# An LSTM step on VectorE: the first half's o is summed together with the second half's g, i, f, and the second half's o stands ahead of the first half's h

## The chip, the cores and the metric

The kernel runs on one core of a Trainium2 chip. The metric is the device time of one execution in microseconds (us), median of several runs.

## What is computed

The input x (4 x 1024 x 512) goes through four residual layers: a masking one, an LSTM, a gated scan and a second LSTM. Only the two LSTMs are touched. Cut to them:

```python
def step(carry, xw_t):                 # 1024 steps, one after the other, batch 4, H = 512
    prev_h, prev_c = carry
    a = xw_t + prev_h @ Wh             # 4 x 2048
    i, f, o = sigmoid(a[:, :H]), sigmoid(a[:, H:2*H]), sigmoid(a[:, 2*H:3*H])
    g = tanh(a[:, 3*H:])
    next_c = f * prev_c + i * g
    next_h = o * tanh(next_c)
    return (next_h, next_c), next_h

x = x + masked(x, cond)
x = x + lstm(x, cond, L1_Wx, L1_Wh, L1_b)
x = x + gated_scan(x, cond, ...)
x = x + lstm(x, cond, L3_Wx, L3_Wh, L3_b)
```

## The kernel before

One function, `lstm`, makes both LSTMs; its tiles are named p_ in the first and q_ in the second. A loop of 128 rounds holds 8 steps, so one LSTM has 1024 steps and the kernel has 2048. All engines run programs written out by hand; each instruction stands in its engine's queue in the order of the code, and semaphores (`s["..."]`) tie the engines together.

The 512 hidden units are cut in two halves of 256: `first` (its tiles end in A) and `second` (B). In every step:

- TensorE multiplies the f16 weights by h, which is held in two f16 parts (high and low). The gates of the first half gather in bank PA, those of the second in PB. The 28 products that need only the first half's h come first, behind the wait on `h_a`: 16 for PA and 12 for PB. Then come the wait on `h_b`, 16 products for PA (signal `gates_a`) and 20 for PB (`gates_b`). After them TensorE adds products of x for the next steps.
- VectorE transposes the sums in blocks of 32 x 32 into GT (`transposed`, line 593), the gates g, i, f (128 x 192) and the gate o (128 x 64) apart. `both_parts` (line 598) adds the products of the two parts of h and writes the sum to PSUM: PREA and PREB. `multiply` (line 601) and `new_c` (line 604) make the new c, `whole_h` (line 611) the h in f32, `high_h` (line 614) and `low_h` (line 619) the two f16 parts for TensorE. `low_h` signals `h_a` or `h_b`.
- ScalarE takes the tanh of g, i, f (lines 492 and 499; the sigmoids of i and f are made from a tanh), the sigmoid of o (lines 495 and 502, into SIGOA and SIGOB), and the tanh of c (lines 497 and 504, into TCA and TCB).

So h goes once around the three engines in each step, and the next step's products wait for it. An instruction of VectorE that reads what VectorE wrote just before also waits on a semaphore (`tr_a`, `to_a`, `pr_a`, `hi_a` and the like).

Of the kernel before, what the change touches and what calls it, by code (L numbers as in the profile page):

```python
# [250 lines left out]
def lstm(nc, m, tag, x_all, weights, wh, b, wh_there, also_load=()):  # L251
# [6 lines left out]

    with ExitStack() as ctx:
        s = Sems(nc, ctx, tag, "bias biasd biasp exponent usual sxb xh xscaled xhi xw sq vmax root prep zero br0 ones amaxk amax amaxall cond dbl hi lo next "  # L260
                               "gates_a tr_a to_a pre_a preo_a g_a pr_a c_a tc_a hi_a h_a "
                               "gates_b tr_b to_b pre_b preo_b g_b pr_b c_b tc_b hi_b h_b xadd "
                               + " ".join(f"wh{k}" for k in range(wh_there, NC)))
        sbt = lambda n, shape, dt=F32: ctx.enter_context(nc.sbuf_tensor(tag + n, shape, dt))
# [1 line left out]
        M = NF * B  # L266
# [20 lines left out]
        class Half:  # L287


            def __init__(self, name, chunk):  # L290
                at = 0 if chunk == 0 else GA
                self.ks = range(chunk, chunk + NF)
                self.chunks = slice(chunk, chunk + NF)
                self.cols = slice(chunk * B, (chunk + NF) * B)
                self.banks = [pst(f"P{name}{i}") for i in range(2)]
                self.at, self.gif, self.o = at, (at, at + 3 * NF), (at + 3 * NF, at + 4 * NF)
                pre, state = pst("PRE" + name), sbt("GB" + name, [P, 6 * M])
                self.pre_gif, self.pre_o = pre[:, 0:3 * M], pre[:, 3 * M:4 * M]

                blocks = state[:].rearrange("p (n m) -> p n m", m=M)  # L300
                self.tanhs = state[:].rearrange("p (n two m) -> p n two m", two=2, m=M)[:, :, 0, :]
                self.i_f, self.g_c, self.c = self.tanhs[:, 1:3, :], blocks[:, 0:2, :], blocks[:, 1, :]
                self.products = sbt("PR" + name, [P, 2, M])[:]
                self.tanh_c = pst("TC" + name)[:, 0:M]
                self.sig_o = sbt("SIGO" + name, [P, M])

        first, second = Half("A", 0), Half("B", NF)
        wx_sb, stage, w16, wx16, junk = weights
        xt = x_all[:, 0:NC * XCOLS].rearrange("p (c n) -> p c n", c=NC)

# [148 lines left out]
        @block.scalar  # L459
        def _(act):  # L460
            for n in range(SUMS):
                piece = slice(n * T, (n + 1) * T)
                if n >= 8:
                    act.wait_ge(s["sq"], n - 7)
                nc.scalar.activation(junk[:, n % 8, :], x_all[:, piece], ACT.Square, accum_out=sums[:, n:n + 1]).then_inc(s["sq"], 1)
            act.wait_ge(s["amaxall"], 1)
            nc.scalar.activation(root[:], amaxall[:, 1:2], ACT.Sqrt).then_inc(s["root"], 1)
            act.wait_ge(s["prep"], PREP)
            act.wait_ge(s["sq"], SUMS)
            wh_arrived(act)  # L470
            for k in range(NC):
                act.wait_ge(s["dbl"], k + 1)
                for j in range(NJ):
                    last = nc.scalar.activation(w16[:, 0, k, j, :].rearrange("p (gc i) -> p gc i", i=Q),
                                                tile_cols(stage, k, j, 0, NG), ACT.Copy, scale=sch[:])
                last.then_inc(s["hi"], 1)
            for k in range(NC):
                act.wait_ge(s["dbl"], NC + k + 1)
                act.wait_ge(s["lo"], k + 1)
                act.wait_ge(s["cond"], k + 2)  # L480
                for j in range(NJ):
                    last = nc.scalar.activation(wx16[:, k, 0, j, :].rearrange("p (gc i) -> p gc i", i=Q),
                                                tile_cols(wx_sb, k, j, 0, NG), ACT.Copy, scale=sc[:])
                last.then_inc(s["hi"], 1)

            def steps(scale, half_scale):
                nc.scalar.activation(one_sig[:], m.eps[:], ACT.Sigmoid)
                with act.Fori(0, ROUNDS) as r:
                    for u in range(U):
                        now = act.snap(r * U + (u + 1))  # L490
                        act.wait_ge(s["pre_a"], now)
                        nc.scalar.activation(first.tanhs, first.pre_gif.rearrange("p (n m) -> p n m", n=3), ACT.Tanh,  # L492
                                             scale=half_scale).then_inc(s["g_a"], 1)
                        act.wait_ge(s["preo_a"], now)
                        nc.scalar.activation(first.sig_o[:], first.pre_o, ACT.Sigmoid, scale=scale)
                        act.wait_ge(s["c_a"], now)
                        nc.scalar.activation(first.tanh_c, first.c, ACT.Tanh, scale=0.5).then_inc(s["tc_a"], 1)
                        act.wait_ge(s["pre_b"], now)
                        nc.scalar.activation(second.tanhs, second.pre_gif.rearrange("p (n m) -> p n m", n=3), ACT.Tanh,
                                             scale=half_scale).then_inc(s["g_b"], 1)  # L500
                        act.wait_ge(s["preo_b"], now)
                        nc.scalar.activation(second.sig_o[:], second.pre_o, ACT.Sigmoid, scale=scale)
                        act.wait_ge(s["c_b"], now)
                        nc.scalar.activation(second.tanh_c, second.c, ACT.Tanh, scale=0.5).then_inc(s["tc_b"], 1)

            act.wait_ge(s["usual"], 1)
            usual = act.value_load(usual_i[0:1, 0:1], min_val=0, max_val=1)
            with act.If(usual != 0):
                steps(1.0 / (W_TOP * H_SCALE), 0.5 / (W_TOP * H_SCALE))
            with act.Else():  # L510
                steps(inv[:], half_inv[:])

        @block.vector
        def _(dve):
# [107 lines left out]
            with dve.Fori(0, ROUNDS) as r:  # L622
                for v in range(2):
                    for u in range(V):
                        now = dve.snap(r * U + (v * V + u + 1))
                        if u == 0:
                            dve.wait_ge(s["xadd"], dve.snap(r * 2 + (v + 1)))
                        dve.wait_ge(s["gates_a"], now)
                        transposed(first, v, first.gif).then_inc(s["tr_a"], 1)
                        transposed(first, v, first.o).then_inc(s["to_a"], 1)  # L630
                        dve.wait_ge(s["tr_a"], now)
                        both_parts(first.pre_gif, u, first.gif).then_inc(s["pre_a"], 1)
                        dve.wait_ge(s["gates_b"], now)
                        transposed(second, v, second.gif).then_inc(s["tr_b"], 1)
                        dve.wait_ge(s["g_a"], now)
                        multiply(first).then_inc(s["pr_a"], 1)
                        dve.wait_ge(s["to_a"], now)
                        both_parts(first.pre_o, u, first.o).then_inc(s["preo_a"], 1)
                        dve.wait_ge(s["pr_a"], now)
                        new_c(first).then_inc(s["c_a"], 1)  # L640
                        dve.wait_ge(s["tr_b"], now)
                        both_parts(second.pre_gif, u, second.gif).then_inc(s["pre_b"], 1)
                        transposed(second, v, second.o).then_inc(s["to_b"], 1)
                        dve.wait_ge(s["tc_a"], now)
                        whole_h(first, v, u)
                        high_h(first, u).then_inc(s["hi_a"], 1)
                        dve.wait_ge(s["g_b"], now)
                        multiply(second).then_inc(s["pr_b"], 1)
                        dve.wait_ge(s["to_b"], now)
                        both_parts(second.pre_o, u, second.o).then_inc(s["preo_b"], 1)  # L650
                        dve.wait_ge(s["hi_a"], now)
                        low_h(first, v, u).then_inc(s["h_a"], 1)
                        dve.wait_ge(s["pr_b"], now)
                        new_c(second).then_inc(s["c_b"], 1)
                        dve.wait_ge(s["tc_b"], now)
                        whole_h(second, v, u)
                        high_h(second, u).then_inc(s["hi_b"], 1)
                        dve.wait_ge(s["hi_b"], now)
                        low_h(second, v, u).then_inc(s["h_b"], 1)
# [261 lines left out]
```

## Time and profile before

| | before |
|---|---|
| runs, us | 7913.2, 7913.7, 7918.02; median 7913.7 |
| the profiled execution's own time, us | 7913.46 |
| its span, first to last instruction, us | 7911.4 |
| PE (TensorE products) busy | 5366.3 us, 68% |
| DVE (VectorE) busy | 5627.1 us, 71% |
| ACT (ScalarE) busy | 2281.7 us, 29% |
| POOL (GpSimd) busy | 842.9 us, 11% |

A busy time is the sum of an engine's instructions, which may overlap their neighbours' ends; it tells nothing of who waits for whom. The span is what the profiler saw on the core; the execution's own time is 2.1 us longer, for what lies around it.

### The profile page before, as it was taken

What the parts mean: (1) busy time and instruction counts of PE and PEld (TensorE: products, weight loads), DVE (VectorE), ACT (ScalarE), POOL (GpSimd) and SP (SyncE); (2) the same over time, 40 slices, a digit from 0 to 9 for tenths busy, and PEclk for the clock granted to TensorE, in tenths of its full rate; (3) what the DMA queues carried; (4) which work ended last, traced back from release to release, by engine and by line L of the source; (5) the groups of instructions that cost most, each with busy time, mean ns of one, the idle gap of its engine ahead of it and who ended that gap; (6) DMA issues with size and microseconds to landing.
All of it is one profiled execution on the core that took longest, in us unless ns stands there. A gap on an engine that the chain in (4) does not pass through costs nothing. (4 is left out here: it accounts for less than half of the span.)

```text
span 7911.4 us, 404450 instructions
## 1 busy us (share of the span) xinstructions
PE 5366.3 (68%) x169280; PEld 4157.3 (53%) x169280; DVE 5627.1 (71%) x37427; ACT 2281.7 (29%) x12741; POOL 842.9 (11%) x2143
## 2 busy tenths in 40 slices
PE   1566666666666666666983666666666666666666
PEld 1455555555555555555431555555555555555555
DVE  7777777777777777777678777777777777777776
ACT  4322222222222222222354222222222222222222
POOL 5100000000000000000013000000000000000000
PEclk5899999999999999999996999999999999999999
DMA  2000000000000000000001000000000000000001
GB/s 85 17 0 0 0 0 0 0 0 0 0 0 0 0 0 0 0 0 0 0 0 43 0 0 0 0 0 0 0 0 0 0 0 0 0 0 0 0 0 43
DMA packets 32261, 37.24 MB, mean 5 GB/s; under 512 B 6112, under 2 KB 22496, under 8 KB 32224
## 3 DMA queue, kind: packets, MB, share of 16 engines
q1 hardware_dynamic: 32224, 36.76, 1.4%
q8 instruction: 21, 0.34, 0.0%
q14 instruction: 16, 0.13, 0.0%
HBM read 28.34 MB, written 8.39 MB: 5 GB/s over the span
## 5 line engine op out<-in xcount | busy, mean ns | idle before, releaser
L404 PE MATMUL q_PA<-scratch,q_H 128*8 128x256 f16 (+1 forms) x32768 | 1255.2, 273 | 1071.8 <-DVE q_H L619 1071.8
L404 PE MATMUL p_PA<-scratch,p_H 128*8 128x256 f16 (+1 forms) x32768 | 1254.9, 273 | 1071.8 <-DVE p_H L619 1071.8
L404 PEld LDWEIGHTS q_PA<-scratch,q_H 128*8 128x8 f16 (+1 forms) x32768 | 649.7, 90 | 1494.2 <-DVE q_H L619 1359.7
L404 PEld LDWEIGHTS p_PA<-scratch,p_H 128*8 128x8 f16 (+1 forms) x32768 | 649.0, 90 | 1494.6 <-DVE p_H L619 1359.6
L404 PE MATMUL q_PB<-scratch,q_H 128*8 128x256 f16 (+1 forms) x32768 | 1249.7, 273 | 0.0
L404 PE MATMUL p_PB<-scratch,p_H 128*8 128x256 f16 (+1 forms) x32768 | 1249.4, 273 | 0.0
L593 DVE STREAM_TRANSPOSE q_GT<-q_PA 128x192 f32<-128x192 f32 (+1 forms) x2048 | 526.0, 295 | 747.7 <-PE q_PA L404 747.7
L593 DVE STREAM_TRANSPOSE p_GT<-p_PA 128x192 f32<-128x192 f32 (+1 forms) x2048 | 526.5, 295 | 746.7 <-PE p_PA L404 746.7
L404 PEld LDWEIGHTS q_PB<-scratch,q_H 128*8 128x8 f16 (+1 forms) x32768 | 834.5, 92 | 59.8
L404 PEld LDWEIGHTS p_PB<-scratch,p_H 128*8 128x8 f16 (+1 forms) x32768 | 833.5, 92 | 60.8
L492 ACT ACTIVATE q_GBA<-q_PREA 128x24 f32<-128x24 f32 x1024 | 194.7, 190 | 1900.9 <-DVE q_PREA L598 1900.9
L492 ACT ACTIVATE p_GBA<-p_PREA 128x24 f32<-128x24 f32 x1024 | 194.9, 190 | 1900.3 <-DVE p_PREA L598 1900.3
L593 DVE STREAM_TRANSPOSE q_GT<-q_PB 128x192 f32<-128x192 f32 (+1 forms) x2048 | 639.5, 312 | 0.0
L593 DVE STREAM_TRANSPOSE p_GT<-p_PB 128x192 f32<-128x192 f32 (+1 forms) x2048 | 639.4, 312 | 0.0
L384 POOL TENSOR_TENSOR xb<-xb,q_HH 128x64 f32 x256 | 81.9, 320 | 3172.4 <-DVE q_H L619 3172.4
L384 POOL TENSOR_TENSOR xa<-xa,p_HH 128x64 f32 x256 | 81.6, 319 | 3172.7 <-DVE p_H L619 3172.7
L736 PE MATMUL g_z<-xa,scratch 128*128 128x512 f32 x768 | 351.6, 619 | 45.4 <-DVE scratch L788 43.5
L598 DVE TENSOR_TENSOR p_PREB<-p_GT 128x24 f32<-128x24 f32 (+1 forms) x2048 | 361.7, 177 | 0.0
L598 DVE TENSOR_TENSOR q_PREB<-q_GT 128x24 f32<-128x24 f32 (+1 forms) x2048 | 361.5, 177 | 0.0
L619 DVE SCALAR_TENSOR_TENSOR p_H<-p_HH,p_H 128x8 f16<-128x8 f32 x2048 | 334.4, 163 | 35.4
L619 DVE SCALAR_TENSOR_TENSOR q_H<-q_HH,q_H 128x8 f16<-128x8 f32 x2048 | 334.2, 163 | 35.4
L598 DVE TENSOR_TENSOR q_PREA<-q_GT 128x24 f32<-128x24 f32 (+1 forms) x2048 | 359.3, 175 | 0.0
(220 smaller groups left out, 9390.6 us busy)
## 6 DMA issues: line engine op xcount, KB each, us to landing
scratch<-in_x_dram SPq DMA_DIRECT2D x8, 1024.0 KB, 5.4
out_dram<-xa SPq DMA_DIRECT2D x16, 512.0 KB, 6.1
xb<-in_L_cond_Wx_dram SPq DMA_DIRECT2D x8, 384.0 KB, 6.8
xb<-in_L_cond_Wh_dram SPq DMA_DIRECT2D x8, 384.0 KB, 6.7
xa<-in_L_cond_Wx_dram SPq DMA_DIRECT2D x8, 384.0 KB, 5.9
xa<-in_L_cond_Wh_dram SPq DMA_DIRECT2D x8, 384.0 KB, 6.1
xb<-in_L_cond_Wx_dram SPq DMA_DIRECT2D x8, 128.0 KB, 7.0
xb<-in_L_cond_Wh_dram SPq DMA_DIRECT2D x8, 128.0 KB, 6.8
```

The source lines that it names most:

```text
L384: nc.gpsimd.tensor_tensor(here, here, HH[:, v].rearrange("p u (c b) -> p c u b", b=B), ALU.add).then_inc(s["xadd"], 1)
L404: last = nc.tensor.matmul(half.banks[buf][Q * j:Q * j + rows, 0:GA * Q], H[:, u, k, 0:rows], w16[:, part, k, j, half_cols(half)], start=False,
L492: nc.scalar.activation(first.tanhs, first.pre_gif.rearrange("p (n m) -> p n m", n=3), ACT.Tanh, scale=half_scale).then_inc(s["g_a"], 1)
L593: return nc.vector.transpose(GT[:, lo:hi, :].rearrange("p g n -> p (g n)"), half.banks[v][:, (lo - half.at) * Q:(hi - half.at) * Q])
L598: return nc.vector.tensor_tensor(by_unit(dst), GT[:, lo:hi, at:at + B], GT[:, lo:hi, at + B:at + 2 * B], ALU.add)
L619: return nc.vector.scalar_tensor_tensor(nxt[:, :, B:2 * B], by_unit(HH[:, v, u, half.cols]), H_SCALE, nxt[:, :, 0:B], ALU.mult, ALU.subtract)
L736: last = nc.tensor.matmul(banks[w * 2 + n % 2][:], wt[:, w, k, c * P:(c + 1) * P], m.xa[:, k, blk * TBB:(blk + 1) * TBB], start=(k == 0), ...
```

## The change

The sum (`both_parts`) of the first half's o is no longer an operation of its own. GT holds the first half's o right in front of the second half's g, i, f, so one operation of 32 columns writes all four to PREB, and signals `pre_b`. The second half's o now goes to PREA; its transpose and its sum stand ahead of the first half's `whole_h`, where the sum stood behind the second half's `multiply`. The semaphores `to_a` and `preo_a` go; ScalarE's sigmoid of the first half's o waits on `pre_b`, and its tanh of the second half's g, i, f, which comes later in the same queue, has no wait of its own left.

```diff
--- before.py
+++ after.py
@@ -258,7 +258,7 @@
 
     with ExitStack() as ctx:
         s = Sems(nc, ctx, tag, "bias biasd biasp exponent usual sxb xh xscaled xhi xw sq vmax root prep zero br0 ones amaxk amax amaxall cond dbl hi lo next "
-                               "gates_a tr_a to_a pre_a preo_a g_a pr_a c_a tc_a hi_a h_a "
+                               "gates_a tr_a pre_a g_a pr_a c_a tc_a hi_a h_a "
                                "gates_b tr_b to_b pre_b preo_b g_b pr_b c_b tc_b hi_b h_b xadd "
                                + " ".join(f"wh{k}" for k in range(wh_there, NC)))
         sbt = lambda n, shape, dt=F32: ctx.enter_context(nc.sbuf_tensor(tag + n, shape, dt))
@@ -295,7 +295,9 @@
                 self.banks = [pst(f"P{name}{i}") for i in range(2)]
                 self.at, self.gif, self.o = at, (at, at + 3 * NF), (at + 3 * NF, at + 4 * NF)
                 pre, state = pst("PRE" + name), sbt("GB" + name, [P, 6 * M])
-                self.pre_gif, self.pre_o = pre[:, 0:3 * M], pre[:, 3 * M:4 * M]
+
+                self.pre_gif, self.pre_o = (pre[:, 0:3 * M], None) if chunk == 0 else (pre[:, M:4 * M], None)
+                self.pre = pre
 
                 blocks = state[:].rearrange("p (n m) -> p n m", m=M)
                 self.tanhs = state[:].rearrange("p (n two m) -> p n two m", two=2, m=M)[:, :, 0, :]
@@ -305,6 +307,9 @@
                 self.sig_o = sbt("SIGO" + name, [P, M])
 
         first, second = Half("A", 0), Half("B", NF)
+        assert first.o[1] == second.gif[0]
+        first.pre_o, pre_o_and_gif, o_and_gif = second.pre[:, 0:M], second.pre[:, 0:4 * M], (first.o[0], second.gif[1])
+        second.pre_o = first.pre[:, 3 * M:4 * M]
         wx_sb, stage, w16, wx16, junk = weights
         xt = x_all[:, 0:NC * XCOLS].rearrange("p (c n) -> p c n", c=NC)
 
@@ -491,11 +496,10 @@
                         act.wait_ge(s["pre_a"], now)
                         nc.scalar.activation(first.tanhs, first.pre_gif.rearrange("p (n m) -> p n m", n=3), ACT.Tanh,
                                              scale=half_scale).then_inc(s["g_a"], 1)
-                        act.wait_ge(s["preo_a"], now)
+                        act.wait_ge(s["pre_b"], now)
                         nc.scalar.activation(first.sig_o[:], first.pre_o, ACT.Sigmoid, scale=scale)
                         act.wait_ge(s["c_a"], now)
                         nc.scalar.activation(first.tanh_c, first.c, ACT.Tanh, scale=0.5).then_inc(s["tc_a"], 1)
-                        act.wait_ge(s["pre_b"], now)
                         nc.scalar.activation(second.tanhs, second.pre_gif.rearrange("p (n m) -> p n m", n=3), ACT.Tanh,
                                              scale=half_scale).then_inc(s["g_b"], 1)
                         act.wait_ge(s["preo_b"], now)
@@ -627,27 +631,25 @@
                             dve.wait_ge(s["xadd"], dve.snap(r * 2 + (v + 1)))
                         dve.wait_ge(s["gates_a"], now)
                         transposed(first, v, first.gif).then_inc(s["tr_a"], 1)
-                        transposed(first, v, first.o).then_inc(s["to_a"], 1)
+                        transposed(first, v, first.o)
                         dve.wait_ge(s["tr_a"], now)
                         both_parts(first.pre_gif, u, first.gif).then_inc(s["pre_a"], 1)
                         dve.wait_ge(s["gates_b"], now)
                         transposed(second, v, second.gif).then_inc(s["tr_b"], 1)
                         dve.wait_ge(s["g_a"], now)
                         multiply(first).then_inc(s["pr_a"], 1)
-                        dve.wait_ge(s["to_a"], now)
-                        both_parts(first.pre_o, u, first.o).then_inc(s["preo_a"], 1)
+                        dve.wait_ge(s["tr_b"], now)
+                        both_parts(pre_o_and_gif, u, o_and_gif).then_inc(s["pre_b"], 1)
                         dve.wait_ge(s["pr_a"], now)
                         new_c(first).then_inc(s["c_a"], 1)
-                        dve.wait_ge(s["tr_b"], now)
-                        both_parts(second.pre_gif, u, second.gif).then_inc(s["pre_b"], 1)
                         transposed(second, v, second.o).then_inc(s["to_b"], 1)
+                        dve.wait_ge(s["to_b"], now)
+                        both_parts(second.pre_o, u, second.o).then_inc(s["preo_b"], 1)
                         dve.wait_ge(s["tc_a"], now)
                         whole_h(first, v, u)
                         high_h(first, u).then_inc(s["hi_a"], 1)
                         dve.wait_ge(s["g_b"], now)
                         multiply(second).then_inc(s["pr_b"], 1)
-                        dve.wait_ge(s["to_b"], now)
-                        both_parts(second.pre_o, u, second.o).then_inc(s["preo_b"], 1)
                         dve.wait_ge(s["hi_a"], now)
                         low_h(first, v, u).then_inc(s["h_a"], 1)
                         dve.wait_ge(s["pr_b"], now)
```

VectorE's queue in one step, from the first half's `multiply` to the second half's `new_c`. PRA and PRB are the products i*g and f*c, GBA and GBB hold the gates and c, HH is the f32 h, H the f16 parts. Before:

```order
L601 SCALAR_TENSOR_TENSOR p_PRA<-p_GBA 128x16 [waits p_g_a]
L598 TENSOR_TENSOR p_PREA<-p_GT 128x8 [waits p_to_a]
L604 SCALAR_TENSOR_TENSOR p_GBA<-p_PRA 128x8 [waits p_pr_a]
L598 TENSOR_TENSOR p_PREB<-p_GT 128x24 [waits p_tr_b]
L593 STREAM_TRANSPOSE p_GT<-p_PB 128x64
L611 TENSOR_TENSOR p_HH<-p_SIGOA,p_TCA 128x8 [waits p_tc_a]
L614 SCALAR_TENSOR_TENSOR p_H<-p_SIGOA,p_TCA 128x2x4
L601 SCALAR_TENSOR_TENSOR p_PRB<-p_GBB 128x16 [waits p_g_b]
L598 TENSOR_TENSOR p_PREB<-p_GT 128x8 [waits p_to_b]
L619 SCALAR_TENSOR_TENSOR p_H<-p_HH,p_H 128x2x4 [waits p_hi_a]
L604 SCALAR_TENSOR_TENSOR p_GBB<-p_PRB 128x8 [waits p_pr_b]
```

After the change:

```order
L605 SCALAR_TENSOR_TENSOR p_PRA<-p_GBA 128x16 [waits p_g_a]
L602 TENSOR_TENSOR p_PREB<-p_GT 128x32 [waits p_tr_b]
L608 SCALAR_TENSOR_TENSOR p_GBA<-p_PRA 128x8 [waits p_pr_a]
L597 STREAM_TRANSPOSE p_GT<-p_PB 128x64
L602 TENSOR_TENSOR p_PREA<-p_GT 128x8 [waits p_to_b]
L615 TENSOR_TENSOR p_HH<-p_SIGOA,p_TCA 128x8 [waits p_tc_a]
L618 SCALAR_TENSOR_TENSOR p_H<-p_SIGOA,p_TCA 128x2x4
L605 SCALAR_TENSOR_TENSOR p_PRB<-p_GBB 128x16 [waits p_g_b]
L623 SCALAR_TENSOR_TENSOR p_H<-p_HH,p_H 128x2x4 [waits p_hi_a]
L608 SCALAR_TENSOR_TENSOR p_GBB<-p_PRB 128x8 [waits p_pr_b]
```

Eleven instructions are ten now. The sum of 8 columns behind the first `multiply` is gone and the one of 32 columns stands in its place, ahead of `new_c`; the sum of the second half's o moved from behind the second `multiply` to ahead of the first half's `whole_h` (L611 before, L615 now), and stands right behind the transpose that it reads.

ScalarE's queue in one step, the same tiles. Before:

```order
L492 ACTIVATE p_GBA<-p_PREA 128x3x8 [waits p_pre_a]
L495 ACTIVATE p_SIGOA<-p_PREA 128x8 [waits p_preo_a]
L497 ACTIVATE p_TCA<-p_GBA 128x8 [waits p_c_a]
L499 ACTIVATE p_GBB<-p_PREB 128x3x8 [waits p_pre_b]
L502 ACTIVATE p_SIGOB<-p_PREB 128x8 [waits p_preo_b]
L504 ACTIVATE p_TCB<-p_GBB 128x8 [waits p_c_b]
```

After the change:

```order
L497 ACTIVATE p_GBA<-p_PREA 128x3x8 [waits p_pre_a]
L500 ACTIVATE p_SIGOA<-p_PREB 128x8 [waits p_pre_b]
L502 ACTIVATE p_TCA<-p_GBA 128x8 [waits p_c_a]
L503 ACTIVATE p_GBB<-p_PREB 128x3x8
L506 ACTIVATE p_SIGOB<-p_PREA 128x8 [waits p_preo_b]
L508 ACTIVATE p_TCB<-p_GBB 128x8 [waits p_c_b]
```

The order is the same; the second row waits for the sum of 32 columns now, and the fourth for nothing.

## Rows read from the trace of the kernel before

**Rows 1.** The page: span, and busy time, share and instructions of PE.
```profile
span 7911.4 us, 404450 instructions
...
PE 5366.3 (68%) x169280; PEld 4157.3 (53%) x169280; DVE 5627.1 (71%) x37427; ACT 2281.7 (29%) x12741; POOL 842.9 (11%) x2143
```

**Rows 2.** The page's costliest groups: count, busy, mean ns of one, idle before and its releaser.
```profile
L404 PE MATMUL q_PA<-scratch,q_H 128*8 128x256 f16 (+1 forms) x32768 | 1255.2, 273 | 1071.8 <-DVE q_H L619 1071.8
...
L492 ACT ACTIVATE q_GBA<-q_PREA 128x24 f32<-128x24 f32 x1024 | 194.7, 190 | 1900.9 <-DVE q_PREA L598 1900.9
L492 ACT ACTIVATE p_GBA<-p_PREA 128x24 f32<-128x24 f32 x1024 | 194.9, 190 | 1900.3 <-DVE p_PREA L598 1900.3
```

**Rows 3.** Timeline of one step: start us, length us, engine, line, operation, [idle before <-releaser].
```profile
3008.92 0.18 DVE L601 SCALAR_TENSOR_TENSOR p_PRA<-p_GBA 128x16 f32<-128x16 f32 x1
3009.01 0.17 DVE L598 TENSOR_TENSOR p_PREA<-p_GT 128x8 f32<-128x8 f32 x1
3009.13 0.17 DVE L604 SCALAR_TENSOR_TENSOR p_GBA<-p_PRA 128x8 f32<-128x8 f32 x1
3009.21 0.18 ACT L495 ACTIVATE p_SIGOA<-p_PREA 128x8 f32<-128x8 f32 x1 [0.33 <-DVE p_PREA L598]
3009.21 0.18 DVE L598 TENSOR_TENSOR p_PREB<-p_GT 128x24 f32<-128x24 f32 x1
3009.31 0.24 DVE L593 STREAM_TRANSPOSE p_GT<-p_PB 128x64 f32<-128x64 f32 x1
3009.33 0.18 ACT L497 ACTIVATE p_TCA<-p_GBA 128x8 f32<-128x8 f32 x1
3009.44 0.18 ACT L499 ACTIVATE p_GBB<-p_PREB 128x24 f32<-128x24 f32 x1
3009.54 0.16 DVE L611 TENSOR_TENSOR p_HH<-p_SIGOA,p_TCA 128x8 f32<-128x8 f32 x1
3009.62 0.15 DVE L614 SCALAR_TENSOR_TENSOR p_H<-p_SIGOA,p_TCA 128x8 f16<-128x8 f32 x1
3009.69 0.17 DVE L601 SCALAR_TENSOR_TENSOR p_PRB<-p_GBB 128x16 f32<-128x16 f32 x1
3009.78 0.17 DVE L598 TENSOR_TENSOR p_PREB<-p_GT 128x8 f32<-128x8 f32 x1
3009.86 0.16 DVE L619 SCALAR_TENSOR_TENSOR p_H<-p_HH,p_H 128x8 f16<-128x8 f32 x1
3009.93 0.16 DVE L604 SCALAR_TENSOR_TENSOR p_GBB<-p_PRB 128x8 f32<-128x8 f32 x1
3009.98 0.18 ACT L502 ACTIVATE p_SIGOB<-p_PREB 128x8 f32<-128x8 f32 x1 [0.36 <-DVE p_PREB L598]
...
3010.07 0.62 PE L404 MATMUL p_PA<-scratch,p_H 128*24 128x256 f16 x16 [1.09 <-DVE p_H L619]
3010.13 0.18 ACT L504 ACTIVATE p_TCB<-p_GBB 128x8 f32<-128x8 f32 x1
3010.34 0.16 DVE L611 TENSOR_TENSOR p_HH<-p_SIGOB,p_TCB 128x8 f32<-128x8 f32 x1 [0.25 <-ACT p_TCB L504]
...
3010.42 0.16 DVE L614 SCALAR_TENSOR_TENSOR p_H<-p_SIGOB,p_TCB 128x8 f16<-128x8 f32 x1
...
3010.61 0.17 DVE L619 SCALAR_TENSOR_TENSOR p_H<-p_HH,p_H 128x8 f16<-128x8 f32 x1
...
3010.84 0.61 PE L404 MATMUL p_PA<-scratch,p_H 128*24 128x256 f16 x16
...
3011.50 0.51 DVE L593 STREAM_TRANSPOSE p_GT<-p_PA 128x192 f32<-128x192 f32 x2 [0.73 <-PE p_PA L404]
```

**Rows 4.** Groups by shape from 3000 to 3800 us: busy us, mean ns of one, idle before.
```profile
L593 DVE STREAM_TRANSPOSE p_GT<-p_PB 128x64 f32<-128x64 f32 x229 | 55.7, 243 | 0.0
...
L598 DVE TENSOR_TENSOR p_PREB<-p_GT 128x24 f32<-128x24 f32 x229 | 42.2, 184 | 0.0
...
L598 DVE TENSOR_TENSOR p_PREB<-p_GT 128x8 f32<-128x8 f32 x229 | 38.7, 169 | 0.0
```

## The prediction, made before the changed kernel had run

> **What bounds the kernel now.** I read the page first, for who is busy and how often each group runs; then the timeline of one step, for the order in which the work hands over; then the groups by shape, for lengths finer than the timeline's 0.01 us. The page says that no engine is full: TensorE's products fill 68% of the span [rows 1], and in one LSTM TensorE stands idle for 1071.8 us ahead of the products into PA, all of it put down to VectorE's write of H [rows 2]. That is 1.05 us in each of 1024 steps, and the counts of ScalarE's first tanh, 1024 for p_ and for q_, give 2048 steps in all [rows 2]. The loop is a chain: 0.01 us more or less in a step is 20.5 us of the time. What counts is therefore only where h lands, not how busy VectorE is.
>
> The timeline shows the chain [rows 3]. I count from the first half's `multiply` at 3008.92. ScalarE's tanh of c starts at 0.41, VectorE's `whole_h` for the first half at 0.62, `low_h` at 0.94, and TensorE starts at 1.15, 0.05 behind the end of `low_h`. Meanwhile VectorE issues `new_c` of the second half at 1.01, ScalarE takes its tanh at 1.21, `whole_h` follows at 1.42, and `low_h` of the second half runs from 1.69 to 1.86. TensorE comes to the products that need it at 1.92, which is again 0.05 to 0.06 behind.
>
> Two things are to be seen there. First, from `whole_h` at 0.62 to `new_c` at 1.01 VectorE has no gap: `high_h`, `multiply`, the sum of the second half's o, `low_h` and `new_c` start 0.07 to 0.09 apart, each before its forerunner has ended [rows 3]. VectorE's issue sets the pace in this stretch. Just ahead of it VectorE is idle: the transpose of o starts at 0.39 and `whole_h` only at 0.62, because it waits for ScalarE's tanh (0.41 plus 0.18, plus 0.03 for the handover). Second, TensorE's two waits are almost in balance. Its 28 products from 1.15 last until 1.92, and h of the second half would let it go on at about 1.86 + 0.055 = 1.915. So the next step's gates come earlier only if both halves of h do, and the second half has at most about 0.01 us to spare.
>
> **The change, part by part.**
>
> *The sum of the first half's o goes, the next sum is wider.* A sum of 8 columns takes 169 ns and one of 24 takes 184 [rows 4], so 16 columns cost 15 ns and 32 columns should take 192. The wide sum stands where the small one stood, at 0.09, and ends at 0.28. Its transpose (of the second half's g, i, f) is long done. `new_c` isn't issue-bound here: it starts at 0.21, which is the end of `multiply` at 0.18 and 0.03 of handover [rows 3]. It stays at 0.21, since a sum of 24 columns holds the queue for 0.10 at most (3009.21 to 3009.31) and this one for about as much.
>
> *ScalarE's sigmoid of the first half's o waits for the wide sum.* It now starts at 0.28 + 0.03 = 0.31 to 0.32 where it started at 0.29. The tanh of c would be ready at 0.21 + 0.17 + 0.03 = 0.41, but ScalarE starts its operations no closer than about 0.115 (3009.33 to 3009.44) [rows 3], so it moves to 0.43, and its result reaches VectorE at 0.43 + 0.18 + 0.03 = 0.64. The second half's tanh follows at 0.55 instead of 0.52; it is needed by `multiply` only at about 0.80 and ends at 0.72, so this costs nothing. If that cover were gone it would cost its 0.02 to 0.03.
>
> *The transpose of the second half's o comes earlier, its sum stands right behind it.* This is the new wait. The transpose starts 0.08 behind `new_c`, at 0.29. It takes 243 ns [rows 4], so it ends at 0.53. The wait `to_b` was free before, as the sum came 0.47 after the transpose's start. Now the sum must stand still until about 0.53 + 0.034 = 0.567, and `whole_h`, `high_h` and everything else on VectorE are queued behind it. A sum of 8 columns that has waited lets the next one start after about 0.08, as `whole_h` does for `high_h` (3009.54 to 3009.62) [rows 3]. So `whole_h` starts at 0.647 instead of 0.62: the new wait and ScalarE's 0.64 come out nearly together, and the first half's h starts 0.03 late. No row shows a sum waiting directly for its transpose. The bounds of the handover are the shortest one that the rows show, 0.03 (`multiply` to `new_c`), and the longest, 0.055 (`low_h` to TensorE). I take 0.034, because producer and consumer are both VectorE here as for `multiply` and `new_c`.
>
> *The sum of the second half's o leaves the dense stretch.* Before, `low_h` came 0.32 behind `whole_h`. Now only `high_h` and `multiply` stand between, which would allow 0.24, but `low_h` reads what `high_h` wrote and waits for it. In the second half this wait is bare: from `high_h` to `low_h` it takes 0.19 (3010.42 to 3010.61) [rows 3]. So `low_h` comes 0.08 + 0.19 = 0.27 behind `whole_h`, 0.05 closer. Together with the 0.03 lost in front, `low_h` starts at 0.92 instead of 0.94; with the third decimal (`whole_h` at 0.647 to 0.65) I take 0.015 us earlier.
>
> *The second half's `new_c`.* Its `multiply` starts 0.15 behind `whole_h`, at 0.80, takes 0.17 and hands over at 1.00. Issue alone would allow it one spacing behind `low_h`, also at about 1.00. Before it stood at 1.01. So the second half gains only about 0.0075. From there on the chain is unchanged. The sigmoid of the second half's o is ready far ahead: its input is there at 0.567 + 0.17 = 0.74, and it runs long before the tanh of c at 1.20.
>
> *TensorE.* Its first 28 products come 0.015 earlier. The second half's h comes 0.0075 earlier and had 0 to 0.01 to spare, so the following products come between 0.0075 and 0.015 earlier. I take 0.0125.
>
> **The sum.** 2048 x 0.0125 = 26 us. Preparation, scan and load are untouched. Against the profiled execution's 7913.46 us (its span of 7911.4 [rows 1] and 2.1 around it) this gives 7887.9. That execution lies 0.2 us under the median of 7913.7, so I forecast 7888. The uncertainty is large against the gain, since several differences of 0.01 enter. The forecast's own range is 0.007 to 0.022 per step, 7869 to 7899. Its lower end is that of a `whole_h` bound by ScalarE alone with a handover rounded in its favour, and its upper end that of no slack at TensorE.
>
> A rule speaks to the new wait. The row says that a VectorE operation which reads the one before it starts 0.19 behind it, against 0.07 to 0.09 for a neighbour that doesn't [rows 3]; so the semaphore between dependent neighbours has a price of about 0.10 here, and by this row the sum is the one above. The Trainium skill (VectorE: DVE Perf Modes, The DRAIN you can't avoid) says that in a chain of VectorE operations a semaphore after each "costs nothing extra", and its rules for kernel authors say to keep the number of operations small and not that of semaphores. By that, this change would simply save one operation's issue in each step. The trace disagrees for operations as short as these.
>
> **The rivals.**
>
> 1. *No change* (2.2 in 10). The early wait takes as much as the thinner stretch gives. If the wait holds `whole_h` to 0.66, 0.012 later than I take it, `low_h` stands 0.003 earlier than before and the second half's `new_c` 0.005 later, which TensorE's slack covers in part. That gives 7908 to 7920. For it speaks that the second half's gain is only 0.0075; against it that each handover in the sum is shown with a spread under 0.01.
>
> 2. *Slower* (1.3 in 10), by one mechanism: VectorE stands still in front of `whole_h`, waiting for the transpose of an o that nobody needs yet. With the handover at its upper bound of 0.055, `whole_h` is at 0.668 to 0.67, `low_h` 0.006 later than before and `new_c` 0.0135 later; less the slack this is some 0.01 a step and 7934. If the transpose, with another forerunner, also took 0.02 more, it would be 0.03 and 7975. It decides from `whole_h` at about 0.665 on. Against it stands that 243 ns is a mean over 229 calls [rows 4] and the transpose finds VectorE without backlog.
>
> 3. *Much faster* (0.8 in 10). The wait for one's own results costs nothing, and one operation fewer is one spacing fewer in the dense stretch: `whole_h` at ScalarE's 0.64, `low_h` three spacings behind at 0.88, `new_c` at 0.96. Both are 0.05 to 0.06 earlier; 0.05 x 2048 = 102 us gives 7811. The 0.19 between `high_h` and `low_h` [rows 3] speaks against it. The Trainium skill's rule above would lead here.
>
> 4. *The change frees VectorE, but only the first half's h* (inside the forecast). If the second half's `new_c` doesn't move at all, only TensorE's slack is won, 0 to 0.01 a step: 7893 to 7914.
>
> **How the numbers follow.** About 0.2%, 16 us, is what can be told from no change. The forecast, with its neighbour 4, holds 5.7 in 10, and of it nearly all lies over 16 us. Rival 3 adds to faster; so faster has 0.65, same 0.22, slower 0.13. The range runs from 7864 (0.024 a step, ScalarE's bound with some of rival 3) to 7920 (the end of rival 1), and leaves rival 2, and most of rival 3, outside.
>
> **What the changed profile would show.** VectorE's timeline in a step has the wide sum at 0.09 with about 192 ns; `new_c` still at 0.21; the transpose of o at 0.29; its sum at 0.56 to 0.57; `whole_h` at 0.64 to 0.65; `low_h` at 0.92; the second `new_c` at 1.00. ScalarE's first tanh of c starts at 0.43. TensorE's idle time ahead of PA falls from 1071.8 us per LSTM by some 13 us. The forecast is wrong if the wide sum holds `new_c` past 0.21, if the sum of the second half's o starts later than 0.59, if `low_h` follows `high_h` by another distance than 0.19, or if TensorE's second wait now ends last by more than its slack.

## The result and the profile after

| | before | changed |
|---|---|---|
| median, us (15 runs each) | 7914.04 | 7896.71 |
| lowest to highest, us | 7912.29 to 7918.02 | 7895.09 to 7898.26 |
| ratio, 95% interval | | 0.9978 (0.9970 to 0.9986) |
| span of the profiled execution, us | 7911.4 | 7894.5 |

The change makes the kernel 17 us or 0.22% faster; a second measurement, the last run below, gave 0.9973 (0.9963 to 0.9983). The forecast was 7888, 26 us faster, in a range of 7864 to 7920.

The changed kernel's page, for comparison with [rows 1, 2]:

```profile
span 7894.5 us, 402402 instructions
...
PE 5371.6 (68%) x169280; PEld 4152.5 (53%) x169280; DVE 5546.4 (70%) x35379; ACT 2263.5 (29%) x12741; POOL 843.5 (11%) x2143
...
L409 PE MATMUL q_PA<-scratch,q_H 128*8 128x256 f16 (+1 forms) x32768 | 1258.3, 274 | 1058.9 <-DVE q_H L623 1058.9
```

TensorE's idle time ahead of PA is 1058.9 us in an LSTM instead of 1071.8, as the forecast's "some 13 us" had it; that alone doesn't show a gain of 26 us, since the rest of the step can grow. It did: the products into PA themselves are busy for 1258.3 us instead of 1255.2.

The timeline of one step of the changed kernel, against [rows 3]; the first `multiply` is at 3005.56:

```profile
3005.56 0.17 DVE L605 SCALAR_TENSOR_TENSOR p_PRA<-p_GBA 128x16 f32<-128x16 f32 x1
3005.65 0.20 DVE L602 TENSOR_TENSOR p_PREB<-p_GT 128x32 f32<-128x32 f32 x1
3005.77 0.17 DVE L608 SCALAR_TENSOR_TENSOR p_GBA<-p_PRA 128x8 f32<-128x8 f32 x1
3005.85 0.24 DVE L597 STREAM_TRANSPOSE p_GT<-p_PB 128x64 f32<-128x64 f32 x1
3005.89 0.18 ACT L500 ACTIVATE p_SIGOA<-p_PREB 128x8 f32<-128x8 f32 x1 [0.36 <-DVE p_PREB L602]
3005.97 0.18 ACT L502 ACTIVATE p_TCA<-p_GBA 128x8 f32<-128x8 f32 x1
...
3006.13 0.18 DVE L602 TENSOR_TENSOR p_PREA<-p_GT 128x8 f32<-128x8 f32 x1
3006.21 0.16 DVE L615 TENSOR_TENSOR p_HH<-p_SIGOA,p_TCA 128x8 f32<-128x8 f32 x1
3006.28 0.16 DVE L618 SCALAR_TENSOR_TENSOR p_H<-p_SIGOA,p_TCA 128x8 f16<-128x8 f32 x1
...
3006.47 0.17 DVE L623 SCALAR_TENSOR_TENSOR p_H<-p_HH,p_H 128x8 f16<-128x8 f32 x1
3006.56 0.17 DVE L608 SCALAR_TENSOR_TENSOR p_GBB<-p_PRB 128x8 f32<-128x8 f32 x1
...
3006.70 0.62 PE L409 MATMUL p_PA<-scratch,p_H 128*32 128x256 f16 x16 [1.08 <-DVE p_H L623]
...
3007.24 0.17 DVE L623 SCALAR_TENSOR_TENSOR p_H<-p_HH,p_H 128x8 f16<-128x8 f32 x1
...
3007.47 0.61 PE L409 MATMUL p_PA<-scratch,p_H 128*32 128x256 f16 x16
```

Counted from that `multiply`, these are the places, before, as forecast, and as they came:

| | before | forecast | after |
|---|---|---|---|
| wide sum | | 0.09 | 0.09 |
| first `new_c` | 0.21 | 0.21 | 0.21 |
| transpose of the second half's o | 0.39 | 0.29 | 0.29 |
| ScalarE's first tanh of c | 0.41 | 0.43 | 0.41 |
| sum of the second half's o | 0.86 | 0.567 | 0.57 |
| first `whole_h` | 0.62 | 0.647 | 0.65 |
| first `low_h` | 0.94 | 0.92 | 0.91 |
| second `new_c` | 1.01 | 1.00 | 1.00 |
| second `low_h` | 1.69 | | 1.68 |

Every hand-over on VectorE stands within 0.01 of its forecast. What the step gives is seen over a longer stretch. VectorE's first transposes of four steps, before; the first and the last row are 8 steps apart, and three rows in between show what runs at the start of the long step (POOL is GpSimd):

```profile
3001.15 0.51 DVE L593 STREAM_TRANSPOSE p_GT<-p_PA 128x192 f32<-128x192 f32 x2 [0.73 <-PE p_PA L404]
...
3018.40 0.52 DVE L593 STREAM_TRANSPOSE p_GT<-p_PA 128x192 f32<-128x192 f32 x2 [0.72 <-PE p_PA L404]
3018.45 0.32 POOL L350 TENSOR_TENSOR p_XC<-xa,p_SXB 128x64 f32<-128x64 f32 x1 [0.21 <-issue]
...
3018.73 0.32 POOL L351 TENSOR_TENSOR p_XH<-xa,p_SXB 128x64 f16<-128x64 f32 x1
...
3018.84 0.26 DVE L598 TENSOR_TENSOR p_PREA<-p_GT 128x24 f32<-128x24 f32 x1
...
3021.96 0.52 DVE L593 STREAM_TRANSPOSE p_GT<-p_PA 128x192 f32<-128x192 f32 x2 [0.73 <-PE p_PA L404]
...
3028.88 0.52 DVE L593 STREAM_TRANSPOSE p_GT<-p_PA 128x192 f32<-128x192 f32 x2 [0.73 <-PE p_PA L404]
```

And after the change, also 8 steps:

```profile
3001.25 0.51 DVE L597 STREAM_TRANSPOSE p_GT<-p_PA 128x192 f32<-128x192 f32 x2 [0.72 <-PE p_PA L409]
...
3011.57 0.52 DVE L597 STREAM_TRANSPOSE p_GT<-p_PA 128x192 f32<-128x192 f32 x2 [0.72 <-PE p_PA L409]
...
3015.13 0.51 DVE L597 STREAM_TRANSPOSE p_GT<-p_PA 128x192 f32<-128x192 f32 x2 [0.72 <-PE p_PA L409]
...
3028.90 0.51 DVE L597 STREAM_TRANSPOSE p_GT<-p_PA 128x192 f32<-128x192 f32 x2 [0.72 <-PE p_PA L409]
```

27.73 us became 27.65, 0.010 a step (the span's 16.9 us over 2048 steps are 0.008). The two transposes in the middle of each block are the start and the end of a step that is the first of a round of the loop, one in 8. It takes 3.56 us before and 3.56 after, where the others take 3.45 and 3.44. Over all rounds of both traces such a step gained 0.004 us and each of the others 0.009.

Why is this step 0.11 us longer than the others? In it GpSimd prepares x for later steps, three operations of 64 columns, and the second of them lies beside VectorE's sum of the first half's g, i, f. That sum takes 0.26 us there (0.27 after the change), and 0.17 in the other steps. GpSimd does the same work in the fifth step of each round, but starts it 0.2 us ahead of VectorE's first transpose instead of 0.05 behind it (the row of 3018.45 has 0.21 us of idle time ahead of it for which the profile names no releaser); it is then out of the way of the sum, and that step is no longer than its neighbours. The end of GpSimd's loop stands at this place in its program; whether that is what makes it late isn't shown.

### The profile page after: what moved, and what is told of

The parts are those of the page before. It is cut to its first block and busy times, and to the rows that moved or that the text cites. A ratio compares the mean times of both kernels' runs of the same rounds, so it can differ in the third digit from the quotient of the medians.

```text
span 7894.5 us, 402402 instructions
## 1 busy us (share of the span) xinstructions
PE 5371.6 (68%) x169280; PEld 4152.5 (53%) x169280; DVE 5546.4 (70%) x35379; ACT 2263.5 (29%) x12741; POOL 843.5 (11%) x2143
## 5 line engine op out<-in xcount | busy, mean ns | idle before, releaser
L409 PE MATMUL q_PA<-scratch,q_H 128*8 128x256 f16 (+1 forms) x32768 | 1258.3, 274 | 1058.9 <-DVE q_H L623 1058.9
L602 DVE TENSOR_TENSOR p_PREA<-p_GT 128x24 f32<-128x24 f32 (+1 forms) x2048 | 368.0, 180 | 34.9
L615 DVE TENSOR_TENSOR p_HH<-p_SIGOB,p_TCB 128x8 f32<-128x8 f32 x1024 | 166.2, 162 | 251.9 <-ACT p_TCB L508 251.9
```

Source lines behind the costliest of these rows:

```text
L409: last = nc.tensor.matmul(half.banks[buf][Q * j:Q * j + rows, 0:GA * Q], H[:, u, k, 0:rows], w16[:, part, k, j, half_cols(half)], start=False,
L602: return nc.vector.tensor_tensor(by_unit(dst), GT[:, lo:hi, at:at + B], GT[:, lo:hi, at + B:at + 2 * B], ALU.add)
L615: return nc.vector.tensor_tensor(HH[:, v, u, half.cols], half.sig_o[:], half.tanh_c, ALU.mult)
```

## The experiments

Four ran on one chip, with 7918.55 us for the kernel before; the last three on another, with 7914.31.

**The wide sum alone.** The changed kernel with the sum of the second half's o in its old place:

```diff
-                        dve.wait_ge(s["to_b"], now)
-                        both_parts(second.pre_o, u, second.o).then_inc(s["preo_b"], 1)
                         dve.wait_ge(s["tc_a"], now)
                         whole_h(first, v, u)
                         high_h(first, u).then_inc(s["hi_a"], 1)
                         dve.wait_ge(s["g_b"], now)
                         multiply(second).then_inc(s["pr_b"], 1)
+                        dve.wait_ge(s["to_b"], now)
+                        both_parts(second.pre_o, u, second.o).then_inc(s["preo_b"], 1)
```

> The changed kernel with the sum of the second half's o put back behind the second half's multiply; the sum of 32 columns stays. My theory: the one operation that the wide sum saves lay in a stretch where VectorE waits anyway, so it is worth nothing; whole_h of the first half starts again at 0.62 us behind the first multiply and new_c of the second half at 1.01, and the time is that of the kernel before, 7914 us, within 6. Rival, that the number of VectorE operations sets the time: the gain is kept or grows, 7897 us or less.

Measured: 7918.14 us, ratio 1.0000 (0.9991 to 1.0009). Its timeline; the first `multiply` is at 3005.41:

```profile
3005.41 0.17 DVE L605 SCALAR_TENSOR_TENSOR p_PRA<-p_GBA 128x16 f32<-128x16 f32 x1
...
3006.03 0.16 DVE L615 TENSOR_TENSOR p_HH<-p_SIGOA,p_TCA 128x8 f32<-128x8 f32 x1
...
3006.35 0.16 DVE L623 SCALAR_TENSOR_TENSOR p_H<-p_HH,p_H 128x8 f16<-128x8 f32 x1
3006.43 0.16 DVE L608 SCALAR_TENSOR_TENSOR p_GBB<-p_PRB 128x8 f32<-128x8 f32 x1
```

`whole_h` is at 0.62, `low_h` at 0.94, the second `new_c` at 1.02. One VectorE operation in each of 2048 steps is gone and the time is the same. The rival that the number of operations counts has fallen.

**The move alone.** The kernel before, with two sums, and only this moved (the sum goes to TCB's bank):

```diff
                         transposed(second, v, second.o).then_inc(s["to_b"], 1)
+                        dve.wait_ge(s["to_b"], now)
+                        both_parts(second.pre_o, u, second.o).then_inc(s["preo_b"], 1)
                         dve.wait_ge(s["tc_a"], now)
                         whole_h(first, v, u)
                         high_h(first, u).then_inc(s["hi_a"], 1)
                         dve.wait_ge(s["g_b"], now)
                         multiply(second).then_inc(s["pr_b"], 1)
-                        dve.wait_ge(s["to_b"], now)
-                        both_parts(second.pre_o, u, second.o).then_inc(s["preo_b"], 1)
```

> The kernel before, with its two separate sums of first o and second g, i, f, and only the sum of the second half's o moved to stand right behind its transpose, ahead of the first half's whole_h (it is written to the bank of TCB, since PREB is being read then). My theory: the transpose starts at 0.39 us behind the first multiply, its sum waits until 0.67, whole_h starts at 0.75 instead of 0.62, low_h and the second new_c come 0.075 to 0.09 us late; 8080 to 8095 us. So the move alone costs about 2.2% and the wide sum is what makes room for it. Rival, that the move alone brings the gain because the stretch behind whole_h becomes thinner and VectorE was idle where the sum stands now: 7897 us or less.

Measured: 8089.8 us, ratio 1.0217 (1.0201 to 1.0232), inside the expected 8080 to 8095. Its timeline, the first `multiply` at 3006.62:

```profile
3006.62 0.18 DVE L604 SCALAR_TENSOR_TENSOR p_PRA<-p_GBA 128x16 f32<-128x16 f32 x1
...
3007.01 0.24 DVE L596 STREAM_TRANSPOSE p_GT<-p_PB 128x64 f32<-128x64 f32 x1
...
3007.29 0.17 DVE L601 TENSOR_TENSOR p_TCB<-p_GT 128x8 f32<-128x8 f32 x1
3007.37 0.15 DVE L614 TENSOR_TENSOR p_HH<-p_SIGOA,p_TCA 128x8 f32<-128x8 f32 x1
...
3007.64 0.17 DVE L622 SCALAR_TENSOR_TENSOR p_H<-p_HH,p_H 128x8 f16<-128x8 f32 x1
3007.72 0.17 DVE L607 SCALAR_TENSOR_TENSOR p_GBB<-p_PRB 128x8 f32<-128x8 f32 x1
```

The transpose starts at 0.39, its sum at 0.67, `whole_h` at 0.75, `low_h` at 1.02, the second `new_c` at 1.10. So the wait in front of `whole_h` is real and costs 2.2% where the separate sum of the first half's o keeps the transpose late. The two parts only work together: the wide sum alone is worth nothing, the move alone costs 171 us, and both give 17 us.

**Without the new wait.** The changed kernel, but the early sum reads columns that are ready, so the second half's o gate is computed from the first half's:

```diff
-                        dve.wait_ge(s["to_b"], now)
-                        both_parts(second.pre_o, u, second.o).then_inc(s["preo_b"], 1)
+                        both_parts(second.pre_o, u, first.o).then_inc(s["preo_b"], 1)
                         dve.wait_ge(s["tc_a"], now)
                         whole_h(first, v, u)
+                        dve.wait_ge(s["to_b"], now)
```

> The changed kernel, but the sum of the second half's o reads the first half's o columns, which are long there, so that it needn't wait for the transpose in front of it (the second half's o gate is then a wrong one; the wait for that transpose stands on high_h, where it is over already). My theory: whole_h of the first half goes back from 0.643 to ScalarE's limit, 0.61 us behind the first multiply; both halves' h come 0.03 us earlier; 7831 us (7825 to 7840). Rival, that the wait in front of whole_h costs nothing and the rest of the chain sets the time: 7897 us.

Measured: 7846.18 us, ratio 0.9908 (0.9893 to 0.9923), which is 0.7% or 55 us under the changed kernel by the ratios, and 50 by the spans of the profiled executions (7894.5 and 7844.4); 66 were expected. Its timeline, the first `multiply` at 3003.81:

```profile
3003.81 0.18 DVE L605 SCALAR_TENSOR_TENSOR p_PRA<-p_GBA 128x16 f32<-128x16 f32 x1
...
3004.11 0.24 DVE L597 STREAM_TRANSPOSE p_GT<-p_PB 128x64 f32<-128x64 f32 x1
...
3004.27 0.15 DVE L602 TENSOR_TENSOR p_PREA<-p_GT 128x8 f32<-128x8 f32 x1
...
3004.43 0.16 DVE L615 TENSOR_TENSOR p_HH<-p_SIGOA,p_TCA 128x8 f32<-128x8 f32 x1
...
3004.70 0.17 DVE L623 SCALAR_TENSOR_TENSOR p_H<-p_HH,p_H 128x8 f16<-128x8 f32 x1
3004.79 0.17 DVE L608 SCALAR_TENSOR_TENSOR p_GBB<-p_PRB 128x8 f32<-128x8 f32 x1
```

The sum follows the transpose by 0.16 instead of 0.28, and `whole_h` is back at 0.62. But the second `new_c` comes at 0.98, where the changed kernel has it at 1.00 (0.026 apart in the means over the trace, and 0.032 for `whole_h`): a `whole_h` that has itself waited (for ScalarE) lets `high_h` start 0.08 later, and one that stood behind the sum lets it start after 0.07 (3006.21 to 3006.28 above). That fifth of the gain I had missed. The price of the wait is shown: 50 to 55 us, about three times what the change won.

**The sum on GpSimd.** The changed kernel, with that sum made by GpSimd into SBUF, once per step:

```diff
-        second.pre_o = first.pre[:, 3 * M:4 * M]
+        second.pre_o = sbt("PREO", [P, M])[:]
...
+            def sum_of_o(u, now):
+                lo, hi = second.o
+                at = 2 * B * u
+                pool.wait_ge(s["to_b"], now)
+                nc.gpsimd.tensor_tensor(by_unit(second.pre_o), GT[:, lo:hi, at:at + B], GT[:, lo:hi, at + B:at + 2 * B],
+                                        ALU.add).then_inc(s["preo_b"], 1)
+
             with pool.Fori(0, ROUNDS) as r:
                 for v in range(2):
+                    sum_of_o(0, pool.snap(r * U + (v * V + 1)))
...
                     parts_of_x(xt_ahead[:, :, bass.ds(r * UB + v * VB, VB)], v, pool.snap(r * 2 + (v + 3)))
+                    for u in range(1, V):
+                        sum_of_o(u, pool.snap(r * U + (v * V + u + 1)))
...
-                        dve.wait_ge(s["to_b"], now)
-                        both_parts(second.pre_o, u, second.o).then_inc(s["preo_b"], 1)
```

> The changed kernel with the sum of the second half's o made by GpSimd, into SBUF, in each step; VectorE has neither this operation nor the wait in front of it. My theory: VectorE's chain as without the wait, 7831 us or a few us less, as long as GpSimd's sum of 8 columns ends by 1.05 us behind the first multiply. Rival: GpSimd is slow (its operations of 64 columns take 0.32 us, and its handover isn't shown) or disturbs VectorE, the sigmoid of the second half's o comes after the tanh of c would start, and the time is 7900 us or more.

Measured: 7887.21 us, ratio 0.9960 (0.9947 to 0.9974): better than the changed kernel, far from 7831. The timeline shows a step (first `multiply` at 3009.24) in which GpSimd goes on to its 64-column work on x behind its sum, and at the end the second half's `new_c` of the next one:

```profile
3009.24 0.18 DVE L615 SCALAR_TENSOR_TENSOR p_PRA<-p_GBA 128x16 f32<-128x16 f32 x1
...
3009.86 0.20 POOL L383 TENSOR_TENSOR p_PREO<-p_GT 128x8 f32<-128x8 f32 x1 [1.63 <-DVE p_GT L607]
...
3010.15 0.33 POOL L355 TENSOR_TENSOR p_XC<-xa,p_SXB 128x64 f32<-128x64 f32 x1
3010.22 0.29 DVE L618 SCALAR_TENSOR_TENSOR p_GBB<-p_PRB 128x8 f32<-128x8 f32 x1
...
3010.54 0.18 ACT L518 ACTIVATE p_TCB<-p_GBB 128x8 f32<-128x8 f32 x1 [0.24 <-DVE p_GBB L618]
...
3013.82 0.17 DVE L618 SCALAR_TENSOR_TENSOR p_GBB<-p_PRB 128x8 f32<-128x8 f32 x1
```

GpSimd's sum starts at 0.62, takes 0.20, and is in time. But the second half's `new_c`, which starts beside GpSimd's operation on x, takes 0.29 us instead of 0.17, and the tanh of c starts at 1.30 instead of about 1.20. So neither my theory nor its rival had it: the large operations that I had placed behind the sum are what costs. VectorE's longer operation ends at 3010.51, 0.03 behind the end of GpSimd's at 3010.48. In the fifth step of each round the same happens to the first half's `low_h`, which takes 0.26 us instead of 0.17.

This run also settles the long step of the kernel before. GpSimd's work on x no longer stands at the start of the round here. The step of these rows is the first of a round, and VectorE's sum of the first half's g, i, f in it is back at 0.17 us:

```profile
3008.81 0.17 DVE L612 TENSOR_TENSOR p_PREA<-p_GT 128x24 f32<-128x24 f32 x1
```

So it isn't VectorE's own crossing of the loop's branch that lengthens this sum; it goes with GpSimd's large operation beside it.

**The same with the work on x at the start of each group.**

```diff
                 for v in range(2):
-                    sum_of_o(0, pool.snap(r * U + (v * V + 1)))
...
                     parts_of_x(xt_ahead[:, :, bass.ds(r * UB + v * VB, VB)], v, pool.snap(r * 2 + (v + 3)))
-                    for u in range(1, V):
+                    for u in range(V):
                         sum_of_o(u, pool.snap(r * U + (v * V + u + 1)))
```

> As the run before with the sum of the second half's o on GpSimd, but GpSimd's three operations of 64 columns on x stand at the start of each group of four steps again, ahead of the first sum of o. In that run the first step of each group had its second new_c and h late, by 0.1 to 0.2 us, while these three ran beside VectorE's dense stretch; the other steps took 3.41 to 3.42 us. My theory: the three operations then lie beside TensorE's products, every step takes 3.41 to 3.42 us, and the time is 7810 to 7825 us. Rival, that GpSimd's sum itself, once per step, disturbs VectorE or comes late: 7885 us as before.

Measured: 7848.62 us, ratio 0.9918 (0.9904 to 0.9931). The slow steps are gone, as expected, but the time is 24 us over the expected range. VectorE's first transposes of three steps in a row, with one sum between them:

```profile
3015.84 0.51 DVE L606 STREAM_TRANSPOSE p_GT<-p_PA 128x192 f32<-128x192 f32 x2 [0.73 <-PE p_PA L418]
...
3019.25 0.52 DVE L606 STREAM_TRANSPOSE p_GT<-p_PA 128x192 f32<-128x192 f32 x2 [0.72 <-PE p_PA L418]
...
3019.68 0.28 DVE L611 TENSOR_TENSOR p_PREA<-p_GT 128x24 f32<-128x24 f32 x1
...
3022.79 0.51 DVE L606 STREAM_TRANSPOSE p_GT<-p_PA 128x192 f32<-128x192 f32 x2 [0.72 <-PE p_PA L418]
```

The first takes 3.41 us, as expected for all, so GpSimd's own sum of 8 columns costs the chain nothing; the second, the first step of a round, takes 3.54. My figure had left these steps out: 256 of them at 0.13 us more are 33 us, which brings the time back into the range. The sum of 24 columns takes 0.28 us in this step, again beside GpSimd's second operation on x. The expectation that these operations lie beside TensorE's products alone was wrong for one step in 8.

**GpSimd's sum with two separate sums on VectorE.** The kernel before with the same `sum_of_o`, so that both of the change's parts are undone:

```diff
+        second.pre_o = sbt("PREO", [P, M])[:]
...
                         multiply(second).then_inc(s["pr_b"], 1)
-                        dve.wait_ge(s["to_b"], now)
-                        both_parts(second.pre_o, u, second.o).then_inc(s["preo_b"], 1)
```

> The kernel before (its two separate sums of the first half's o and of the second half's g, i, f) with the sum of the second half's o on GpSimd. My theory: the first half's whole_h stays at ScalarE's limit with two sums as with one, so the wide sum is worth nothing once nothing waits in front of whole_h; the same time as with the wide sum and GpSimd, within 10 us. Rival, that the wide sum carries part of the gain: slower than that kernel by 0.3% or more.

Measured: 7845.76 us, ratio 0.9913 (0.9899 to 0.9926), 3 us from the kernel with the wide sum. Seven steps in 8 take 3.415 us in both, so where nothing stands in front of `whole_h`, the wide sum is worth nothing. The 3 us lie in the first steps of the rounds of the second LSTM, where GpSimd's work meets another VectorE operation. This is the fastest complete kernel here, 48 us under the changed kernel.

**The changed kernel again**, beside the last two.

> The changed kernel once more, beside the two others on one chip: 0.998 of the kernel before.

Measured: 7893.62 us, ratio 0.9973 (0.9963 to 0.9983), 21 us under the kernel before.

## Why the prediction was right

*What bounds the kernel.* The chain of h, not an engine's busy time: the wide-sum-alone kernel has 2048 VectorE operations fewer and the same time.

*The wide sum.* 192 ns were expected. The groups by shape of the changed kernel, 3000 to 3800 us, show 198, and `new_c` stays at 0.21:

```profile
L623 DVE SCALAR_TENSOR_TENSOR p_H<-p_HH,p_H 128x8 f16<-128x8 f32 x455 | 76.0, 167 | 7.9
...
L602 DVE TENSOR_TENSOR p_PREB<-p_GT 128x32 f32<-128x32 f32 x227 | 45.0, 198 | 0.0
...
L602 DVE TENSOR_TENSOR p_PREA<-p_GT 128x8 f32<-128x8 f32 x227 | 39.9, 176 | 7.7
...
L608 DVE SCALAR_TENSOR_TENSOR p_GBB<-p_PRB 128x8 f32<-128x8 f32 x227 | 37.9, 167 | 0.0
```

*ScalarE.* This step was wrong, without effect. I took 0.115 us as the closest spacing of two of its operations and moved the tanh of c to 0.43. It starts at 0.41, 0.08 behind the sigmoid (3005.89, 3005.97). The kernel without the new wait has `whole_h` at 0.62, and so ScalarE's limit is there, not at 0.64. Had the spacing held, ScalarE alone would have kept `whole_h` to 0.64 and the wait would have cost little; it holds `whole_h` up by 0.032 and costs 50 to 55 us.

*The new wait.* It came as forecast, 0.57 and then 0.65. The row of the 8-column sum shows it bare: 7.7 us idle over 227 calls, 0.034 us each, the handover that I had taken from `multiply` and `new_c`. In the kernel without the wait the same sum is this row:

```profile
L602 DVE TENSOR_TENSOR p_PREA<-p_GT 128x8 f32<-128x8 f32 x222 | 32.8, 148 | 0.0
```

No idle time, and 148 ns instead of 176. The sum of rival 3, in which waiting for one's own neighbour costs nothing, has thereby fallen. So has its rule for operations this short: the Trainium skill (VectorE: DVE Perf Modes, The DRAIN you can't avoid) gives a semaphore in a chain no extra cost, and here a sum that must wait for the transpose in front of it starts 0.28 us behind it and one that need not 0.16. Rival 2's mechanism exists, and the move alone shows it in full; with the wide sum `whole_h` stays at 0.65, short of the 0.665 from which it would have decided.

*The dense stretch.* `low_h` 0.92 and the second `new_c` 1.00 were forecast; in the step shown they came at 0.91 and 1.00, in the mean over the trace at 0.918 and 1.003.

*The sum.* The mechanism was right and its size, 0.0125 us for each of 2048 steps, was too large; 0.008 to 0.010 were measured. Means over the two traces show where it went. They are in ns from the first `multiply`, over 1774 steps of both LSTMs, without the first step of each round:

| | before | after | earlier by |
|---|---|---|---|
| first `low_h`, start | 937.6 | 918.1 | 19.5 |
| first `low_h`, end | 1096.8 | 1085.1 | 11.7 |
| TensorE's first product | 1152.7 | 1138.9 | 13.8 |
| second `low_h`, end | 1858.7 | 1852.7 | 6.0 |
| TensorE's 29th product, the first that needs it | 1922.4 | 1910.0 | 12.4 |
| TensorE's 44th, the last for PA | 2259.9 | 2250.0 | 9.9 |
| the whole step, transpose to transpose | 3450.8 | 3441.4 | 9.4 |

TensorE's two starts came 0.0138 and 0.0124 us earlier, as forecast (0.015 and 0.0125). For the first this is in part luck. `low_h` started earlier than I took it, by 0.0195 against 0.015, but before it had stood in a backlog and now starts only when its input is there, and takes 167 ns instead of 159 (the second `new_c` likewise 167 instead of 160, its row stands in the groups above). Two misses of opposite sign nearly cancel.

The mis-sized term is the last one: I carried TensorE's 0.0125 unchanged to the end of the step and multiplied it by all 2048 steps. From the 29th product to the 44th it takes 340.0 ns now, where it took 337.5. Before, the 29th started 64 ns behind the end of the second `low_h`, and now 57, so TensorE now waits for the second half's h, and the slack, 0.006 to 0.007 us, is used up. This is what rival 4 spoke of: its band, 7893 to 7914, holds the result too, and half of what the 29th product gained is slack. The wide-sum-alone kernel, which keeps the slack (66 ns), also keeps the 337.5; the kernels of the move alone and without the wait (59 ns each) have 340.6 and 339.8. Why the batch is longer behind such a wait isn't shown. And the first step of each round, beside GpSimd's work, went from 3560.5 to 3556.2 ns, 4.3 instead of 9.4. Together this is 0.0088 a step or 18 us in the loops; the span's 16.9 says that the rest of the kernel gave back 1 us. Against the intervals of the two measurements, 11 to 24 us and 13 to 29 us, the forecast's 26 lies outside the first and inside the second.

## What to carry to other kernels

Moving an operation out of a dense stretch into an idle gap pays only if it is ready there. Its wait stands in an in-order queue in front of everything behind it, so place it by when its input lands, not by where the engine is idle. Removing an operation from a stretch that ends in a wait is worth nothing, but it can be what makes room for a move. If such a small operation isn't needed soon, an idle engine can take it off the chain altogether, as long as that engine's large operations don't fall beside the chain.

When gains are of 0.01 us a step, compare ends, not starts, and follow them to the end of the step. Look at the odd step of a loop by itself, and at what the other engines do in it, before you put its length down to the loop.

## What the runs showed that I had not expected

- A VectorE operation of one shape has several lengths: the sum of 8 columns took 169 ns behind `multiply` [rows 4], 176 where it had to wait for the transpose in front of it, and 148 right behind that transpose without a wait.
- ScalarE started a tanh 0.08 us behind a sigmoid of 8 columns, where the closest pairs in the step shown of the kernel before stood at 0.11 to 0.12. Behind the sigmoid the tanh had waited for `new_c` there, so that pair was no limit.
- Beside a 64-column operation of GpSimd several VectorE operations were held: `new_c` of 8 columns took 0.29 us instead of 0.17, `low_h` 0.26 instead of 0.17, the sum of 24 columns 0.26 instead of 0.17, and each ended 0.02 to 0.05 us behind GpSimd's. The transpose that lay beside the same kind of operation in the fifth step kept its length (0.38). Three such meetings in a round instead of one cost 33 us (0.9960 against 0.9918).
- The kernel before and the changed one pay for such a meeting too, 0.11 us in one step of 8. That is 28 us in all, an estimate from the step lengths and more than the change won. No run here took GpSimd's work out of the way, so it stands open.
